# Graph attention: ScalarE swaps the block sums with PSUM, and TensorE's products of zeros move ahead of the group's sums

### Which function is being tuned?

```python
h   = (x @ W + b).reshape(N, 4, 32)
eij = leaky_relu(s_i[tgt] + s_j[src], 0.2)
m   = segment_max(eij, tgt)
ex  = exp(eij - m[tgt])
out = segment_sum(ex / segment_sum(ex, tgt)[tgt] * h[src], tgt) + h
```

### What does the change do?

The sums of nine blocks are no longer cleared, and VectorE no longer adds them. ScalarE copies the blocks of ACC into PSUM before the group's sums (open_sums) and copies them back afterwards (keep). VectorE's rescale comes after the exponents and waits for the copy back. Of the eight steps of a group VectorE now weighs six and ScalarE two (before four and four). The six products of zeros, which stood ahead of plain(), stand ahead of the sums in main().

```diff
-            own_part = slice(0, K // 2)
+            OWN = 6
+            own_part = slice(0, OWN)
 # ScalarE
-                    def empty(j, r, d):
...
-                        wait(q, s_add, x)
-                        q.copy(SUMS..., bcast(ZERO...)).then_inc(s_cl, 1)
+                    def keep(x, base):
+                        q.wait_ge(s_mm, x + 1)
+                        q.copy(sums_at(base), BANKED).then_inc(s_kept, 1)
+
+                    def open_sums(x, base):
+                        q.wait_ge(s_rs, x + 1)
+                        q.copy(BANKED, sums_at(base)).then_inc(s_cl, 1)
+
+                    def swap(j, r, d):
...
+                        last, base = words_of(q, GB, x - 1, 2, NB - WIN)
+                        keep(x - 1, last)
+                        exponentials(x, rx)
+                        open_sums(x, base)
+
+                    def exponentials(x, rx):
                         q.wait_ge(s_z, 3 * x + 3)
                         q.activation(BELOWZ, Z[rx % 2], ACT.Relu, scale=-1.0).then_inc(s_nz, 1)
                         q.wait_ge(s_nz, x + 1)
                         q.activation(GH[:, rx, :, :, HD], BELOWZ, ACT.Exp, scale=-1.0).then_inc(s_ex, 1)
...
-                        for k in range(K // 2, K):
+                        for k in range(OWN, K):
...
-                        empty(j, r, 0)
+                        swap(j, r, 0)
 # TensorE, plain()
-                        if d and there(x - d) and not (isinstance(x, int) and x < d):
-                            q.wait_ge(s_cl, x - d + 1)
-                            for _ in range(BUSY[1]):
-                                q.matmul(PS[4]..., ZERO..., ZERO..., start=False, stop=False, ...)
 # TensorE, main()
                         q.wait_ge(s_of, x + 1)
                         q.wait_ge(s_cl, x + 1)
+                        for _ in range(BUSY[1]):
+                            q.matmul(PS[4]..., ZERO..., ZERO..., start=False, stop=False, ...)
                         q.wait_ge(s_wd, x + 1)
                         q.wait_ge(s_wa, x + 1)
 # VectorE
-                        wait(q, s_add, x)
+                        wait(q, s_kept, x)
...
-                    def add(j, r, d, at):
...
-                        q.tensor_tensor(a, a, SUMS..., ALU.add).then_inc(s_add, 1)
...
+                        exponents(j, r, 0)
                         rescale(j, r, 0, at)
-                        exponents(j, r, 0)
...
-                        add(j, r, 0, at)
```

More of the change, by code:

```diff
@@ L1713, in attention_pass @@
                 "ids", "ts", "sj", "step", "red", "mx", "c", "clean"))
-            s_hm, s_tm, s_of, s_ot, s_sc, s_z, s_nz, s_ex, s_wd, s_wa, s_mm, s_add, s_md, s_fe, s_rs, s_pl2, s_cl = (own(tag + n) for n in (
-                "hm", "tm", "of", "ot", "sc", "z", "nz", "ex", "wd", "wa", "mm", "add", "md", "fe", "rs", "pl", "cl"))
+            s_hm, s_tm, s_of, s_ot, s_sc, s_z, s_nz, s_ex, s_wd, s_wa, s_mm, s_kept, s_md, s_fe, s_rs, s_pl2, s_cl = (own(tag + n) for n in (
+                "hm", "tm", "of", "ot", "sc", "z", "nz", "ex", "wd", "wa", "mm", "kept", "md", "fe", "rs", "pl", "cl"))
             s_got = [sem(tag + f"got{r}") for r in range(RING)]
@@ L1779, in planes, with sums_at @@
                         q.copy(PLANES[rx % 2][:, DIG:USED], MPW[:, bass.ds(x * MROW, MROW)]).then_inc(s_pl2, 1)
-                    def empty(j, r, d):
+                    def sums_at(base):
+                        return words[:, bass.ds(base * RW, WIN * RW)].rearrange("p (a c) -> p a c", a=3)
+                    BANKED = SUMS.rearrange("p (a c) -> p a c", a=3)[:, :, 0:3 * RW]
+                    def keep(x, base):
[5 more added lines that the diff above has]
+                    def swap(j, r, d):
                         x, rx, jx = behind(j, r, d)
@@ L1784, in empty @@
                             return
-                        wait(q, s_add, x)
-                        q.copy(SUMS.rearrange("p (a c) -> p a c", a=3)[:, :, 0:3 * RW], bcast(ZERO[:, 0:3 * RW].unsqueeze(1), P, 3, 3 * RW)).then_inc(s_cl, 1)
+                        if is_first(x):
+                            [base] = words_of(q, GB, 0, 1, NB - WIN)
+                            exponentials(x, rx)
+                            open_sums(x, base)
+                            return
+                        last, base = words_of(q, GB, x - 1, 2, NB - WIN)
+                        keep(x - 1, last)
+                        exponentials(x, rx)
+                        open_sums(x, base)
+                    def exponentials(x, rx):
+                        q.wait_ge(s_z, 3 * x + 3)
+                        q.activation(BELOWZ, Z[rx % 2], ACT.Relu, scale=-1.0).then_inc(s_nz, 1)
+                        q.wait_ge(s_nz, x + 1)
+                        q.activation(GH[:, rx, :, :, HD], BELOWZ, ACT.Exp, scale=-1.0).then_inc(s_ex, 1)
                     def weights(j, r, d):
@@ L1851, in _ @@
                     schedule(q, 3, body)
+                    [last] = words_of(q, GB, NG - 1, 1, NB - WIN)
+                    keep(NG - 1, last)
+                    q.wait_ge(s_kept, NG)
                 @block.tensor
@@ L1899, in plain @@
                             return
-                        if d and there(x - d) and not (isinstance(x, int) and x < d):
-                            q.wait_ge(s_cl, x - d + 1)
-                            for _ in range(BUSY[1]):
-                                q.matmul(PS[4][:, 0:3 * RW], ZERO[:, 0:P], ZERO[:, 0:3 * RW], start=False, stop=False, skip_group_check=True)
                         q.wait_ge(s_red, PAIRS * x + 3)
@@ L1938, in main @@
                         q.wait_ge(s_cl, x + 1)
+                        for _ in range(BUSY[1]):
+                            q.matmul(PS[4][:, 0:3 * RW], ZERO[:, 0:P], ZERO[:, 0:3 * RW], start=False, stop=False, skip_group_check=True)
                         q.wait_ge(s_wd, x + 1)
@@ L2055, in weigh @@
                         rows = GH[:, rx, own_part, :, 0:HD]
-                        q.tensor_tensor(rows, rows, bcast(GH[:, rx, own_part, :, HD:SUM], P, K // 2, HEADS, HD), ALU.mult).then_inc(s_wd, 1)
+                        q.tensor_tensor(rows, rows, bcast(GH[:, rx, own_part, :, HD:SUM], P, OWN, HEADS, HD), ALU.mult).then_inc(s_wd, 1)
                     def tops(j, r, d, at):
```

### What does the profiler show before the change?

One profiled execution on the slowest core, in us unless ns is written; L12 is line 12 of the kernel. 1 busy time (PEld: TensorE's weight loads), 2 busy tenths in 40 slices (PEclk: granted clock), 3 DMA queues, 4 the chain that ended last, 5 costly groups with the idle time before them and its releaser, 6 DMA issues. The chain is left out here.

```text
span 14875.3 us, 172522 instructions
## 1 busy us (share of the span) xinstructions
PE 7261.2 (49%) x41657; PEld 5629.3 (38%) x41658; DVE 5581.5 (38%) x10024; ACT 2831.1 (19%) x7817; POOL 8259.1 (56%) x8916
## 2 busy tenths in 40 slices
PE   7444444633323333333335957777777773333332
PEld 4333333322222233333334745455555552222222
DVE  5555555321111122222224975555565553111111
ACT  5000000100000012221221025555555552000000
POOL 1666666356666646666664134444444444666665
PEclk8666666766665666665657977777777776666666
DMA  5111111321111111111113831111111112222222
GB/s 182 45 45 45 44 45 44 125 79 45 46 46 46 45 52 45 45 44 45 45 45 104 204 84 38 37 37 37 38 38 38 38 37 51 47 47 47 47 47 58
DMA packets 628752, 846.86 MB, mean 57 GB/s; under 512 B 167762, under 2 KB 464219, under 8 KB 628212
## 3 DMA queue, kind: packets, MB, share of 16 engines
q0 software_dynamic: 270448, 573.37, 14.9%
q1 hardware_dynamic: 225848, 205.13, 4.3%
q10 hardware_dynamic: 131916, 62.14, 1.7%
HBM read 598.43 MB, written 244.10 MB: 57 GB/s over the span
## 5 line engine op out<-in xcount | busy, mean ns | idle before, releaser
L1206 POOL DMA_INDIRECT GF<-TAB,IDXA x3322 | 3206.1, 965 | 1953.7 <-issue 1199.5
L1250 PE MATMUL PSUM<-GF,OH 128*128 x10560 | 2151.4, 382 | 4055.8 <-SPq L1191 2543.1
L1250 PEld LDWEIGHTS PSUM<-GF,OH 128*128 128x128 f32 x10560 | 1963.2, 285 | 4242.2 <-issue 4240.8
L1765 POOL DMA_INDIRECT GF<-HTAB,IDS x1760 | 1669.8, 949 | 1809.8 <-PE PSUM L1942 1082.8
L1123 DVE TENSOR_TENSOR OH<-PSUM,DLOA 128x1024 f32<-128x1024 f32 x660 | 805.1, 1223 | 4821.1 <-remote 2344.8
L1524 POOL DMA_INDIRECT MSG<-GF,IDS x1661 | 1609.9, 969 | 994.1 <-ACT GF L1454 502.7
L1206 POOL DMA_INDIRECT GF<-HROW,IDXA x1661 | 1570.3, 945 | 933.3 <-issue 473.1
L2022 DVE TENSOR_REDUCE SM<-PSUM 128x8 f32<-128x1024 f32 x880 | 1074.0, 1221 | 350.7 <-remote 288.2
L1512 PE MATMUL PSUM<-ACC,SCR 128*128 x3520 | 750.0, 394 | 878.9 <-ACT PSUM L1432 677.3
L1512 PEld LDWEIGHTS PSUM<-ACC,SCR 128*128 128x128 f32 x3520 | 689.9, 295 | 920.2 <-issue 920.2
L1480 DVE CAST SCR<-PSUM 128x1024 f32<-128x1024 bf16 x220 | 269.4, 1225 | 1966.0 <-remote 1613.6
(11 more groups left out here) (388 smaller groups left out, 11110.4 us busy)
## 6 DMA issues: line engine op xcount, KB each, us to landing
GF<-MSG ACTq DMA_DIRECT2D x880, 66.0 KB, 2.2
GF<-MSG SPq DMA_DIRECT2D x880, 66.0 KB, 2.2
GF<-TAB,IDXA POOLq DMA_INDIRECT x3322
TAB<-SCR SPq DMA_DIRECT2D x100, 512.0 KB, 2.6
TAB<-OH SPq DMA_DIRECT2D x96, 512.0 KB, 2.6
GF<-HTAB,IDS POOLq DMA_INDIRECT x1760
MSG<-GF,IDS POOLq DMA_INDIRECT x1661
GF<-HROW,IDXA POOLq DMA_INDIRECT x1661
```

The lines of the kernel that those rows point to most:

```text
L1206: q.indirect_dma_start(G[:, t % RING, k, 0:row], None, table, bass.IndirectOffsetOnAxis(ap=IDXA[:, at:at + 1], axis=0)).then_inc(s_got[t % ...
L1250: m = q.matmul(PSUM[:, bass.ds(places[k], w)], OH[:, r % 2, k, :], GW[:, bass.ds(rows[k], w)], start=False, stop=False, skip_group_check=True)
L1765: q.indirect_dma_start(GT[:, r, k, :], None, HTAB, bass.IndirectOffsetOnAxis(ap=IDS[:, r, k:k + 1], axis=0)).then_inc(s_got[r], 16)
```

### How fast was the old version?

| what | us |
|---|---|
| median of three runs | 14,908.47 |
| the profiled execution, its span | 14,877.14, 14,875.3 |
| attention pass (first to last clearing of the sums) | 8,901.7 to 12,351.8 |
| TensorE busy in 10,800 to 11,200 us, granted clock | 302.46 of 400, 0.78 |
| VectorE, ScalarE, GpSimd busy in the same 400 us | 240.13, 209.93, 198.09 |
| VectorE's sum into ACC, one | 1.393 |
| ScalarE's clearing of the sums, one | 1.152 |
| VectorE's rescale, one | 0.287 |

### What was predicted before the run?

No engine full; a loop through TensorE, VectorE and ScalarE bounds the attention pass. Costs of 2.6 us a group, less 0.7 and 0.7, leave 1.2 us, about 260 us in 220 groups: 15,160 us, range 14,860 to 15,420 us.

### What happened to the run time?

New time over old: 1.0062, so slower.

The changed kernel takes 14,991.91 us (median; 14,952.44 to 15,017.17), the kernel before 14,902.37 us in the same set of runs. The ratio is 1.0062, 95% interval 1.0047 to 1.0077: slower by 90 us, or 0.41 us in each of the 220 groups. Forecast were about 260 us.

A forecast was written before the change was run, and what follows sets the result against it.

The forecast's parts named there:

- The zeros on the loop: Attention pass, between plain distances and sums: six products of zeros, awaited by nothing else there, add 2.0 us a group.
- VectorE's longer chain: VectorE in the attention loop: weighing 6 instead of 4 blocks adds some 0.3 us, the earlier rescale another 0.3 us.
- VectorE's addition off the path: VectorE's sum into the accumulator: removing its 1.39 us takes little from the loop directly, as exponents then wait for scores.
- What comes back: Waits in the attention loop: VectorE's earlier arrival before the exponents returns 0.7 us a group, other waits hide perhaps 0.7 us.
- that has no cause in the program: VectorE's wait before the exponents, 112.3 us in 27 of about 51 groups; arriving 1.4 us earlier shortens it in half.
- zeros hidden behind other waits: Attention loop: other waits like the one before the exponents can hide perhaps 0.7 us of the zeros.

### Why was the prediction only half right?

- **The zeros on the loop: right.** The prediction put the six products of zeros, behind the plain distances and ahead of the sums, on the chain of the loop for 2.0 us a group. In the traces the time from ScalarE's eviction of the plain distances to the sums being complete grew from 1.54 to 3.71 us, 2.17 us. Part of that is the sums themselves: a product of the sums took 332 ns on average instead of 300, and the granted clock over 10,600 to 11,400 us fell from 0.76 to 0.72.
- **VectorE's longer chain: right in kind, and smaller.** Forecast were 0.3 us for the heavier weighing and 0.3 us for the rescale moved ahead of a reduction; the two pieces of the loop grew by 0.17 and 0.23 us. Not all of the 0.23 us is the rescale: with the zeros alone moved that piece grew by 0.14 us. That the costs came to 2.57 us where 2.6 us were forecast is partly luck, as the zeros' term was too small and these two too large.
- **VectorE's addition off the path: not contradicted.** The prediction gave its removal little direct worth. The new block sums with the longer VectorE chain, and the zeros back ahead of the plain distances, took 0.9989 of the time before (0.9974 to 1.0004). No run took the addition away by itself, so a gain and the longer chain may cancel there.
- **What comes back: the step that failed.** The prediction set 0.7 us a group for VectorE arriving earlier at a wait before the exponents "that has no cause in the program", and 0.7 us for zeros hidden behind other waits, together 1.4 us. 2.06 us came back: 1.49 us from the start of the scores to the exponents, and 0.57 us in three other pieces of the loop. So 0.50 us a group was left in the traces, and 0.41 us by the timed runs, instead of 1.2 us. The wait has a cause in the program, the scores, and VectorE's arrival was the wrong reason for its shortening: with its addition gone but the zeros in their old place, the start of the scores to the start of the exponents still took 4.63 us (5.05 before), and with the zeros moved and its addition kept 3.67 us.

The main cause of the measured outcome is the new place of the zeros, which costs over 2 us a group and takes most of it back from waits that come with the gathers. Shown by runs: the move alone made the old kernel take 1.0080 of its time (1.0056 to 1.0105), while all the rest of the change together made no difference that could be measured. With only half of the rows gathered, which takes most of these waits away, the old kernel took 14,340.69 us and the changed one 14,932.06 us: the change then costs 591 us, 2.7 us a group, where with the full gathers it costs 90 us. Part of the 2.7 us, up to 1.2 us, can be TensorE's clock, granted at 0.85 in the one and 0.73 in the other.

The wait in question is one for TensorE, whose products are completed late while a gather lands. With half of the gathering the old loop went from 15.84 to 13.31 us, 2.5 us less, and the changed loop from 16.34 to 16.02 us, 0.3 us less. In the old kernel 55 of 214 groups had their scores begin 1.3 to 2.5 us after the first issue of a gather, and these waited over 8 us for their exponents on average; 134 began 0.9 to 1.3 us after it and waited 3.6 us. In the changed kernel 196 of 214 were of the second kind and 4 of the first; with the zeros moved alone 188 and 4, with all of the change but the zeros 148 and 43.

What stays open is by what path a gather holds TensorE back. Code loading is not needed for it: of the 35 waits of 9 us and over in the old kernel, 8 had no packet of the instruction queues start in the 11 us after the scores began, one of 9.37 us among them. The DMA engines were not full either, with a mean busy share of 0.16 over 10,600 to 11,400 us.

### What carries over to other kernels?

Filler work for TensorE belongs where TensorE waits anyway; between two links of a loop it is paid at once, here with 2.2 us a group. A wait that a trace puts down to a stray DMA or to nothing may be one for TensorE, whose recorded ends can lie well before its semaphores (7.6 us here): compare the waiter's start with the semaphore, and with what else runs then. Before a cost is added up over a loop, it is worth asking which waits of that loop are tied to another clock (here the landing of a gather), because they give back what is spent ahead of them.

### What did the runs show of the hardware?

In one group TensorE's products came 7.6 us late (recorded end 11028.15, semaphore 11035.72) while a gather landed that moved only 55 GB/s. Waits of this kind ended when the gather had landed: of the 35 longest, scores to exponents 9 us and over, 33 ended within 0.6 us after the gather's last rows arrived, and most of them 2.6 to 2.8 us after the start of its last issue. With half of the gathering the attention loop was 2.5 us shorter, although GpSimd had been idle for 410.1 of 800 us in the full kernel; the granted clock was higher too, 0.85 instead of 0.76. Starting the gathers later by one wait shortened scores to exponents from 5.05 to 2.70 us and lengthened the way to the plain distances from 3.18 to 5.74 us: the lateness falls on whichever products run while the rows land.
